# Expert layer: blocks of 128 hidden features from up to down product, in float32r products of high and low parts

## What was changed

Every operand of the expert products is split in a high part (rounded to float32r) and a low part (the rest, in float32r), and each product becomes high x high + high x low + low x high. ScalarE makes the high parts of rows, weights and hidden blocks, VectorE the low parts of rows and hidden blocks, GpSimd those of the weights. The down products are accumulated block by block in four PSUM banks (4 to 7), three blocks behind the up products (`LAG = 3`). The rings of the input rows and of the answer go from two buffers to one, the rows of the next expert are turned behind the fourth up product, and the quantisation of the last layer's weights runs on slices of 256 or 352 columns. Shortened diff:

```diff
 def setup_c(c):
-    r.x, r.y = c.ring("ex_x", 2, [P, QC, D]), c.ring("ex_y", 2, [P, QC, D])
+    r.x, r.y = c.sb("ex_x", [P, QC, D]), c.sb("ex_y", [P, QC, D])
...
-    r.x_t, r.hid = c.ring("ex_xt", 2, [P, KC, CAP]), c.ring("ex_h", 2, [P, MC, CAP])
+    r.x_high, r.x_low = c.ring("ex_xh", 2, [P, KC, CAP], F32R), c.ring("ex_xl", 2, [P, KC, CAP], F32R)
+    r.w1_high, r.w1_low = c.ring("ex_w1h", 2, [P, KC, 2 * P], F32R), c.ring("ex_w1l", 2, [P, KC, 2 * P], F32R)
+    r.w2_high, r.w2_low = c.ring("ex_w2h", 2, [P, 2, D], F32R), c.ring("ex_w2l", 2, [P, 2, D], F32R)
+    r.hid = c.ring("ex_h", 2, [P, CAP])
+    r.high, r.low = c.ring("ex_hh", LAG + 1, [P, CAP], F32R), c.ring("ex_hl", LAG + 1, [P, CAP], F32R)
...
 def sp_c_x(c, queue, e):
-    c.sp.wait_ge(s.turned, 2 * (e - 1))
-    c.nc.sync.dma_start(r.x[par][:, :, :], queue).then_inc(s.x_in[par], 16)
+    c.sp.wait_ge(s.turned, 2 * e)
+    c.nc.sync.dma_start(c.ex.x[:, :, :], queue).then_inc(s.x_in, 16)
...
+def act_c_up_high(c, j):
+    s, r, (par, count) = c.ex.s, c.ex, loaded(j)
+    c.act.wait_ge(s.w_in[par], count)
+    c.act.wait_ge(s.up, 2 * (j - 1))
+    c.nc.scalar.activation(r.w1_high[j % 2][:, :, :], up_piece(r, j), ACT.Copy).then_inc(s.w1_high, 1)
+
+
+def pool_c_up_low(c, j):
+    s, r = c.ex.s, c.ex
+    c.pool.wait_ge(s.w1_high, j + 1)
+    c.nc.gpsimd.tensor_tensor(r.w1_low[j % 2][:, :, :], up_piece(r, j), r.w1_high[j % 2].bitcast(F32)[:, :, :],
+                              ALU.subtract).then_inc(s.w1_low, 1)
...
+def pe_c_up(c, n):
+    s, r, bank = c.ex.s, c.ex, n % 2
+    e, m1 = divmod(n, MC)
+    c.pe.wait_ge(s.x_low, 2 * e + 2)
+    c.pe.wait_ge(s.w1_low, n // 2 + 1)
+    c.pe.wait_ge(*c.bank_out[bank])
...
+    for i, (a, b) in enumerate(((0, 0), (0, 1), (1, 0))):
+        for k in range(KC):
+            m = c.nc.tensor.matmul(c.banks[bank][:, :], w[a][:, k, cols], x[b][:, k, :], start=(i + k == 0), stop=(i + k == 3))
     m.then_inc(s.up, 1)
+    c.bank_out[bank] = (s.hid, n + 1)
...
+def act_c_high(c, n):
+    c.act.wait_ge(s.up, n + 1)
+    c.act.wait_ge(s.down, n - LAG)
+    c.nc.scalar.activation(r.high[n % (LAG + 1)][:, :], c.banks[n % 2][:, :], ACT.Relu,
+                           bias=r.b1[e % 2][:, m1:m1 + 1]).then_inc(s.high, 1)
+
+def act_c_hidden(c, n):
+    c.act.wait_ge(s.low, n - 1)
+    c.nc.scalar.activation(r.hid[n % 2][:, :], c.banks[n % 2][:, :], ACT.Relu,
+                           bias=r.b1[e % 2][:, m1:m1 + 1]).then_inc(s.hid, 1)
+
+def dve_c_low(c, n):
+    c.dve.wait_ge(s.hid, n + 1)
+    c.nc.vector.tensor_tensor(r.low[at][:, :], r.hid[n % 2][:, :], r.high[at].bitcast(F32)[:, :], ALU.subtract).then_inc(s.low, 1)
+
+def pe_c_down(c, n):
+    w = r.w2_high[n // 2 % 2][:, m1 % 2, :], r.w2_low[n // 2 % 2][:, m1 % 2, :]
+    c.pe.wait_ge(s.high, n + 1)
+    c.pe.wait_ge(s.w2_low, n // 2 + 1)
+    for q in range(QC):
...
+        for b in range(2):
+            c.nc.tensor.matmul(c.banks[4 + q][:, 0:D], r.high[at][:, q * P:(q + 1) * P], w[b], start=(m1 + b == 0), stop=False)
+    c.pe.wait_ge(s.low, n + 1)
+    for q in range(QC):
+        m = c.nc.tensor.matmul(c.banks[4 + q][:, 0:D], r.low[at][:, q * P:(q + 1) * P], w[0], start=False, stop=(m1 == MC - 1))
     m.then_inc(s.down, 1)
...
 def dve_c_out(c, e, q):
-    c.dve.wait_ge(s.down, 4 * e + q + 1)
+    c.dve.wait_ge(s.down, MC * (e + 1))
...
 def sp_c_out(c, answer, e):
+    if e < E - 1:
+        c.sp.wait_ge(s.y, QC * (e + 1))
+        c.nc.sync.dma_start(answer, y[:, :, :]).then_inc(s.y_out, 16)
...
 def pe_phase_c(c):
+    for n in range(BLOCKS + LAG):
+        if n < BLOCKS:
+            pe_c_up(c, n)
+        if n % MC == 3 and n // MC + 1 < E:
             for k in range(KC):
-                pe_c_turn(c, e + 1, k)
+                pe_c_turn(c, n // MC + 1, k)
...
+        if n >= LAG:
+            pe_c_down(c, n - LAG)
...
 def act_phase_c(c):
+    for n in range(BLOCKS):
+        if n % 2 == 0 and n // 2 + 1 < PIECES:
+            act_c_up_high(c, n // 2 + 1)
+        if n % 2 == 1:
+            act_c_down_high(c, n // 2)
+        act_c_high(c, n)
+        act_c_hidden(c, n)
+        if n % MC == 4 and n // MC + 1 < E:
             for k in range(KC):
-                act_c_x_t(c, e + 1, k)
+                act_c_x_high(c, n // MC + 1, k)
...
 def dve_phase_c(c):
+    for n in range(BLOCKS + LAG):
+        if n < BLOCKS:
+            dve_c_low(c, n)
...
+        if n >= MC + LAG - 1 and (n - LAG + 1) % MC == 0:
+            for q in range(QC):
+                dve_c_out(c, (n - LAG + 1) // MC - 1, q)
+        for step in range(steps * (n - MC) // (BLOCKS - 2 * MC), steps * (n + 1 - MC) // (BLOCKS - 2 * MC)):
+            if 0 <= step < steps:
+                dve_weights(c, step)
```

More of the change, by code:

```diff
@@ L8 @@
 F32 = mybir.dt.float32
+F32R = mybir.dt.float32r
 BF16 = mybir.dt.bfloat16
@@ L1773, with raw_slice @@
 TURNS = 11
+SLICES = 2 * FC + 4
+def raw_slice(f, n):
+    if n < 2 * FC:
+        return f.raw[n // FC][:, n % FC:n % FC + 1, :]
+    k, half = divmod(n - 2 * FC, 2)
+    return f.raw[2][:, k:k + 1, half * HALF:(half + 1) * HALF]
 def setup_weights(c):
@@ L1795, in raw_weights @@
     s = f.ws = Box()
-    s.loaded, s.quant = c.sem("weights_in", 16 * 11), c.sem("weights_fp4", 30)
+    s.loaded, s.quant = c.sem("weights_in", 16 * 11), c.sem("weights_fp4", 10 * SLICES)
     s.turned, s.copied = c.sem("weightsT"), c.sem("weights_t")
@@ L1824, in dve_weights @@
 def dve_weights(c, n):
-    f, s, raw = c.ff, c.ff.ws, c.ff.raw[n // 10][:, :, :]
+    f, s = c.ff, c.ff.ws
+    part, step = divmod(n, 10)
+    raw = raw_slice(f, part)
     c.dve.wait_ge(s.loaded, 16 * 11)
-    if n % 10 < 8:
-        dve_fp4_step(c, s.quant, n // 10 * 10, n % 10, raw, f.wide)
+    if step < 8:
+        dve_fp4_step(c, s.quant, 10 * part, step, raw, f.wide)
     else:
-        fp4_last_step(c.dve, s.quant, n // 10 * 10, n % 10, raw, raw, f.wide)
+        fp4_last_step(c.dve, s.quant, 10 * part, step, raw, raw, f.wide)
 def pe_weights(c, n):
     f, s, bank = c.ff, c.ff.ws, 6 + n % 2
-    c.pe.wait_ge(s.quant, 10 * min(n // 4, 2) + 10)
+    c.pe.wait_ge(s.quant, 10 * (FC, 2 * FC, SLICES)[min(n // 4, 2)])
     c.pe.wait_ge(*c.bank_out[bank])
@@ L1902, in sp_down_weights @@
     c.nc.sync.dma_start(c.b2[par][:, :], d["L0_ffn_b2"][e].partition_broadcast(P)).then_inc(c.w_in[par], 16)
+BLOCKS = E * MC
+PIECES = BLOCKS // 2
+LAG = 3
 def setup_c(c):
     r = c.ex = Box()
-    r.x, r.y = c.ring("ex_x", 2, [P, QC, D]), c.ring("ex_y", 2, [P, QC, D])
+    r.x, r.y = c.sb("ex_x", [P, QC, D]), c.sb("ex_y", [P, QC, D])
     r.w1, r.w2 = ([t[:, :].rearrange("p (k n) -> p k n", k=n) for t in ring] for ring, n in ((c.w1, KC), (c.w2, MC)))
     r.b1, r.b2 = c.b1, c.b2
-    r.x_t, r.hid = c.ring("ex_xt", 2, [P, KC, CAP]), c.ring("ex_h", 2, [P, MC, CAP])
-    s = r.s = Box()
[L1912 to L1915, removed]
+    r.x_high, r.x_low = c.ring("ex_xh", 2, [P, KC, CAP], F32R), c.ring("ex_xl", 2, [P, KC, CAP], F32R)
[3 more added lines that the diff above has]
+    r.high, r.low = c.ring("ex_hh", LAG + 1, [P, CAP], F32R), c.ring("ex_hl", LAG + 1, [P, CAP], F32R)
+    s = r.s = Box()
+    s.x_in, s.w_in = c.sem("ex_x_in", 16 * E), c.w_in
+    s.turned, s.x_high, s.x_low = c.sem("ex_xT", 2 * E), c.sem("ex_xh", 2 * E), c.sem("ex_xl", 2 * E)
+    s.w1_high, s.w1_low = c.sem("ex_w1_high", PIECES), c.sem("ex_w1_low", PIECES)
+    s.w2_high, s.w2_low = c.sem("ex_w2_high", PIECES), c.sem("ex_w2_low", PIECES)
+    s.up, s.high, s.hid, s.low = (c.sem("ex_" + n, BLOCKS) for n in ("up", "high", "hid", "low"))
+    s.down, s.y, s.y_out = c.sem("ex_down", BLOCKS), c.sem("ex_y", 4 * E), c.sem("ex_y_out", 16 * E)
     s.y_last = c.sem("ex_y_last", 16)
 def sp_c_x(c, queue, e):
-    s, r, par = c.ex.s, c.ex, e % 2
-    c.sp.wait_ge(s.turned, 2 * (e - 1))
-    c.nc.sync.dma_start(r.x[par][:, :, :], queue).then_inc(s.x_in[par], 16)
+    s = c.ex.s
+    c.sp.wait_ge(s.turned, 2 * e)
+    c.nc.sync.dma_start(c.ex.x[:, :, :], queue).then_inc(s.x_in, 16)
 def sp_c_load(c, d, queue, e):
@@ L1928, in sp_c_load @@
         sp_c_x(c, queue, e)
-        c.sp.wait_ge(s.up, 8 * (e - 1))
-        c.sp.wait_ge(s.hid_act, 4 * (e - 1))
-        c.sp.wait_ge(s.hid_dve, 4 * (e - 1))
+        c.sp.wait_ge(s.w1_low, MC // 2 * (e - 1))
+        c.sp.wait_ge(s.hid, MC * (e - 1))
         sp_up_weights(c, d, e)
-        c.sp.wait_ge(s.y, 4 * (e - 1))
+        c.sp.wait_ge(s.w2_low, MC // 2 * (e - 1))
+        c.sp.wait_ge(s.y, QC * (e - 1))
         sp_down_weights(c, d, e)
 def pe_c_turn(c, e, k):
-    s, r, par, bank = c.ex.s, c.ex, e % 2, 6 + k
@@ L1939, in pe_c_turn @@
-    c.pe.wait_ge(s.x_in[par], 16 * (e // 2 + 1))
+    s, r, bank = c.ex.s, c.ex, 2 + k
+    c.pe.wait_ge(s.x_in, 16 * (e + 1))
     c.pe.wait_ge(*c.bank_out[bank])
     for q in range(QC):
-        m = c.nc.tensor.transpose(c.banks[bank][:, q * P:(q + 1) * P], r.x[par][:, q, k * P:(k + 1) * P], c.consts.ident[:, :])
```

(158 more changed lines are left out.)

## The program it belongs to

```python
    buf = jnp.zeros((n_exp, cap, d), x.dtype).at[idx, safe_pos].add(jnp.where(keep[:, None], xf, 0.0))
    h = jax.nn.relu(jnp.einsum('ecd,edh->ech', buf, W1) + b1[:, None, :])
    y = jnp.einsum('ech,ehd->ecd', h, W2) + b2[:, None, :]
```

## Baseline

| | |
|---|---|
| time, median of 3 runs | 3108.81 us (3108.43 to 3112.65) |
| profiled execution: its time, its span | 3104.18 us, 3102.1 us |
| TensorE busy in the span | 2943.6 us (95%) |
| VectorE, ScalarE, GpSimd busy | 2256.0, 1792.9, 1328.1 us |
| mean granted TensorE clock | 0.986 |
| 1300 to 1500 us (experts): TensorE, VectorE, ScalarE, GpSimd busy | 195.33, 64.56, 28.90, 0.00 us, clock 0.97 |
| 1500 to 1700 us (experts): the same | 199.88, 32.90, 26.83, 0.00 us, clock 1.00 |

### One profiled run, no edit

One profiled execution on the slowest core, in us unless ns is written; L12 is line 12 of the kernel. 1 busy time (PEld: TensorE's weight loads), 2 busy tenths in 40 slices (PEclk: granted clock), 3 DMA queues, 4 the chain that ended last, 5 costly groups with the idle time before them and its releaser, 6 DMA issues. The chain is left out here.

```text
span 3102.1 us, 56241 instructions
## 1 busy us (share of the span) xinstructions
PE 2943.6 (95%) x20598; PEld 2067.6 (67%) x20598; DVE 2256.0 (73%) x4843; ACT 1792.9 (58%) x3254; POOL 1328.1 (43%) x1923
## 2 busy tenths in 40 slices
PE   5899999999999999799999898899999999999998
PEld 3666666666666666566666665677777777777776
DVE  4788888888888876233111287589998998998786
ACT  5788888888888874211111133465565565555553
POOL 4477677776777763100000163133343333333331
PEclk8999999999999999899999999999999999999999
DMA  8988877778888774533323354645445544544430
GB/s 158 160 116 123 118 110 109 110 116 116 116 113 123 113 105 103 195 107 127 126 90 124 104 176 138 151 93 87 85 70 83 88 71 77 83 82 68 61 52 18
DMA packets 303523, 330.85 MB, mean 107 GB/s; under 512 B 36534, under 2 KB 280102, under 8 KB 303248
## 3 DMA queue, kind: packets, MB, share of 16 engines
q1 hardware_dynamic: 288848, 303.19, 53.5%
q0 software_dynamic: 6144, 15.68, 2.2%
q10 hardware_dynamic: 8256, 8.39, 0.8%
HBM read 110.60 MB, written 65.08 MB: 57 GB/s over the span
## 5 line engine op out<-in xcount | busy, mean ns | idle before, releaser
L654 DVE TENSOR_REDUCE xa_mx<-bank 128x2 f32<-128x512 f32 x1024 | 663.4, 685 | 154.0 <-PE bank L644 147.4
L733 ACT ACTIVATE xa_p<-bank 128x512 f32<-128x512 f32 x1024 | 567.8, 600 | 280.5 <-PE bank L723 260.4
L2195 POOL DMA_INDIRECT sa_y<-expert_out,sa_s x64 | 68.4, 1069 | 501.7 <-DMA expert_out<-ex_y 484.1
L752 PE MATMUL bank<-xa_p,xa_v 128*32 128x256 f32 x4096 | 268.7, 386 | 4.6 <-DVE xa_p L742 3.7
L1084 ACT ACTIVATE xa_p<-bank 128x384 f32<-128x384 f32 x512 | 230.9, 496 | 61.6 <-PE bank L1072 58.1
L1971 ACT ACTIVATE ex_h<-bank,ex_b 128x512 f32<-128x512 f32 x64 | 44.0, 687 | 362.9 <-PE bank L1960 362.9
L1093 POOL TENSOR_SCALAR_AFFINE_SELECT xa_p<-xa_p 128x256 f32<-128x256 f32 x512 | 204.8, 424 | 81.3 <-ACT xa_p L1084 80.8
L1990 PE MATMUL bank<-ex_w,ex_h 128*128 128x256 f32 x1024 | 224.8, 381 | 1.2 <-issue 0.9
L1960 PE MATMUL bank<-ex_xt,ex_w 128*128 128x512 f32 x512 | 224.6, 597 | 0.7 <-ACT ex_xt L1951 0.7
L644 PE MATMUL bank<-xa_ks,xa_qs 96*128 96x256 bf16 x1024 | 188.0, 275 | 28.5 <-DMA xa_qs<-xa_pq 16.3
L1990 PEld LDWEIGHTS bank<-ex_w,ex_h 128*128 128x128 f32 x1024 | 193.7, 190 | 30.2 <-issue 4.9
(11 more groups left out here) (306 smaller groups left out, 6821.5 us busy)
## 6 DMA issues: line engine op xcount, KB each, us to landing
ex_w<-ra_parts SPq DMA_DIRECT2D x384, 128.0 KB, 4.6
xa_ks<-xa_pk SPq DMA_DIRECT2D x384, 128.0 KB, 4.8
ex_w<-in_L_ffn_W SPq DMA_DIRECT2D x32, 1024.0 KB, 7.0
xa_qs<-xa_pq SPq DMA_DIRECT2D x192, 128.0 KB, 6.7
ex_w<-xa_pq SPq DMA_DIRECT2D x192, 128.0 KB, 4.3
ra_x<-in_x SPq DMA_DIRECT2D x32, 256.0 KB, 10.3
xa_ctx<-in_ctx_t SPq DMA_DIRECT2D x64, 128.0 KB
queue<-zeros ACTq DMA_DIRECT2D x4, 2048.0 KB, 11.2
```

Of the source, the lines that this page charges most:

```text
L654: c.nc.vector.tensor_reduce(c.xa.row_max[:, :, n], halves(c.banks[2 + n % 2]), AX.X, ALU.max).then_inc(s.max_taken, 1)
L733: c.nc.scalar.activation(c.xa.p_beside[:, n // 2 % 4, :, n % 2, :], halves(c.banks[n % 2]), ACT.Exp, scale=SCALE).then_inc(s.exp, 1)
L752: m = c.nc.tensor.matmul(bank[WIDE * quad:WIDE * quad + WIDE, at + q0:at + S], v[:, kc, 4 * g + quad, :], p(4 * g + quad, kc), start=(kc = ...
```

## Timing with the edit

Run time went up by 1.2%.

The changed kernel takes 3148.62 us (median of 4 runs, 3142.48 to 3153.42) against 3110.73 us (3108.43 to 3112.97) of the kernel before in the same comparison: ratio 1.0121, 95% interval 1.0101 to 1.0141, so 38 us slower. The profiled execution took 3153.42 us with a span of 3151.7 us.

What follows compares the result with a forecast made beforehand. It took TensorE in the expert stage as the bound: 3108.8 - 103 (cheaper products) + 97 (waits for input) + 4 (start and tail) = 3107, plus 8 for the clock, gives 3115 us, range 3075 to 3175.

Steps and rivals of the forecast that it cites:

- the likeliest of the three: Outcome chances against the kernel before: faster by over 0.2% 0.34, within 0.2% 0.18, slower 0.48.
- its term for the clock: Renewed gaps in the expert stage may lower TensorE's granted clock: 8 us added.
- The products get cheaper: Expert stage: one instruction per float32r product instead of two, 2.7 us a block, 128 blocks 346 us, 103 us less.
- ScalarE and GpSimd do not bound: Expert stage: ScalarE needs about 2.1 us a block and GpSimd 1.3, so neither bounds.
- The transposes wait for rows whose load sits behind the store and its four adds: Expert stage: TensorE stands 6.9 us for the next expert's input in each of 14 experts, 97 us.
- Its four parts: Before the input lands: adds' delayed start 1.0 us, four adds 1.7, to the load's issue 0.4, to its landing 5.0.
- Start and tail: Expert stage: a longer start and four adds at the tail add 4 us.
- The strongest way to the other side: Input lands early enough that the transposes stand only 3 us, saving 55 us and giving 3060 us; no separate chance given.

## Review

### Why the prediction was nearly right, and where its sum was off

The prediction was 3115 us in a range of 3075 to 3175, with slower the likeliest of the three; measured were 3148.6 us, 38 us slower. The main cause of the outcome is that TensorE stands for the next expert's rows in 14 of 16 experts, 90 us, and then works at half clock, 29 to 33 us, which is more than the 88 us that the cheaper products save. The rows are late because the change transposes them behind the fourth up product of an expert, while the sync queue still issues their load only behind the previous expert's store. With only the issue order in the sync queue changed, so that this load goes ahead of that store, the kernel took 3032.2 us, 116 us less than the changed kernel and 75 us less than the one before.

That slower came out is only in part to the credit of the prediction's sum: without its term for the clock it stood at 3107 us, level with the kernel before, and with it 6 us above. The loss was clear because two of its terms were too favourable, and the wide range took them in.

Point by point:

- **The products get cheaper.** Foreseen: one instruction per float32r product, 2.7 us a block instead of 3.5, 103 us less. The number of instructions was right; the rate was not. Foreseen were 0.11 us for 256 columns and 0.215 us for 512, with 0.1 us a block on top; measured were 0.119 and 0.232 us, 2.82 us a block, 88 us less. This term was mis-sized by 15 us. The rate had been taken from bfloat16 instructions of the kernel before, four of which took 0.60 us and one alone 0.27 us, so that 256 columns come to 0.107 to 0.11 us; float32r is some 10% slower than that.
- **ScalarE and GpSimd do not bound.** Right: with the waits gone, in 160 us of the expert stage TensorE was busy 159.4, VectorE 113.8, ScalarE 102.9 and GpSimd 73.7 us.
- **The transposes wait for rows whose load sits behind the store and its four adds.** Right in mechanism and in size: 6.9 us in each of 14 experts foreseen, 6.4 measured, 90 us instead of 97. (Its four parts, 1.0, 1.7, 0.4 and 5.0 us, add up to 8.1 and not 8.2. In one wait they were 0.7, 1.4, 0.4 and 4.9 us, 7.4 in all, of which an up product hid 1.5.) With a second buffer for the rows given back, at the same issue order, the kernel took 3148.0 us, so the single buffer is not the cause. With the transposes three blocks later, at the same issue order, this wait was gone in all 14 experts. So it is the load behind the store and the early transposes together.
- **Start and tail.** 4 us foreseen, 2.0 + 1.5 us measured.
- **The granted clock.** This is the step of the sum that failed most: 8 us foreseen, 29 to 33 us measured. Behind one of the waits the granted clock was 0.56 over 3.7 us, and behind all 14 eight transposes took 1.97 instead of 1.03 us. When the wait was filled with 24 unused products of 512 columns the kernel took 3115.3 us, 33 us less than without them, although the rows came no sooner, and the granted clock stayed at 1.00. The Trainium skill says in "TensorE: Matmul & The Clock Gate", section "HAM oscillation — how this bites in real kernels", that where a wait for a DMA stands ahead of every tile the clock is throttled again each time and every tile begins cold. The rows of the changed kernel agree: granted clock 0.50 behind all 14 waits.
- **The strongest way to the other side**, a wait of only 3 us and 3060 us, did not come; but the transposes placed three blocks later had such a wait of 2.95 us at another place, and took 3092.1 us.

The terms as measured, -88 + 90 + 33 + 3.5, give +38.5 us. The two misses, 15 and 25 us, point the same way, and together with 7 us too much for the wait they make up the 33 us by which 3115 fell short.

### What to carry to other kernels

Before a consumer is moved earlier in an engine's program, read what its load is issued behind: a load in an in-order queue is as late as the last wait ahead of it, and a second buffer did not repair that here (3148.0 us with it, 3148.6 without). A short wait of TensorE that recurs in every tile can cost more than its length, here 8.5 to 8.8 us for 6.4. When a restructured kernel with cheaper arithmetic comes out slower, look for the one new waiting row first; here the place of one load in the issue order turned a loss of 38 us into a gain of 75 us.

### What the runs showed of the hardware

- A float32r product is one instruction where the float32 product is two: 0.232 us for 512 columns and 0.119 us for 256, with 128x128 weights loaded anew for each; a float32 product of 256 columns took 224.8 / 512 = 0.44 us. Three float32r products thus cost 0.36 us against 0.44 for 256 columns, a gain of a fifth and no more. What makes up the 10% over bfloat16 (0.107 to 0.11 us for 256 columns) was not tried.
- In the changed kernel all 14 waits of TensorE, 5.7 to 7.3 us long, were followed by half clock. With unused products in the wait, the 14 rests of 0.2 to 1.7 us behind them were not (granted clock 1.00 in them and behind them). With the transposes three blocks later, 12 of 14 waits of 2.1 to 4.4 us were, and a shorter one could be while a longer one was not.
- VectorE instructions became several times longer while GpSimd subtracted. In the changed kernel, the same VectorE instruction at a time when GpSimd was idle and then together with the GpSimd instruction under it:

```profile
1503.65 0.29 DVE L1755 TENSOR_SCALAR fp_p<-fp_p 128x256 f32<-128x256 f32 x1
...
1530.77 1.36 DVE L1755 TENSOR_SCALAR fp_p<-fp_p 128x256 f32<-128x256 f32 x1
```

```profile
1530.68 1.30 POOL L2026 TENSOR_TENSOR ex_w2l<-ex_w,ex_w2h 128x512 fp32r<-128x512 f32 x1 [1.82 <-ACT ex_w2h L2020]
```

The second ends at 1532.13, just behind GpSimd's end at 1531.98. The Trainium skill says in "SBUF — State Buffer", section "Who interferes with whom", that a VectorE instruction in a mode which uses two SBUF ports contends with GpSimd for a port pair, and that whoever issues first holds the pair for its whole instruction while the other is blocked. These rows agree: GpSimd began at 1530.68, ahead of VectorE's 1530.77. It cost no time in the changed kernel, since between the first up product and the last down product no wait of TensorE there was for VectorE.
